# A graph network with experts: the first ten chunks gathered from x and normalised in the ring

**Profiler page.** One profiled execution on the slowest core, in us unless ns is written; L12 is line 12 of the kernel. 1 busy time (PEld: TensorE's weight loads), 2 busy tenths in 40 slices (PEclk: granted clock), 3 DMA queues, 4 the chain that ended last, 5 costly groups with the idle time before them and its releaser, 6 DMA issues.

```text
span 1012.1 us, 23615 instructions
## 1 busy us (share of the span) xinstructions
PE 890.5 (88%) x5336; PEld 767.9 (76%) x5336; DVE 589.5 (58%) x1743; ACT 219.7 (22%) x323; POOL 644.5 (64%) x687
## 2 busy tenths in 40 slices
PE   1498897998988989798989899999999897999996
PEld 1386685877767868686877777788887787999996
DVE  6754454554544545244556665557655643789997
ACT  4011111111111112101121111113111113566562
POOL 3577777777777777377777777777777761022133
PEclk9989999999999999969999999999999998999999
DMA  8434546434446454233534445334443342554641
GB/s 255 132 113 120 189 119 193 117 116 146 120 116 229 122 145 116 61 108 111 147 106 121 148 116 150 116 115 116 120 116 112 111 153 81 171 176 133 185 139 28
DMA packets 75580, 133.86 MB, mean 132 GB/s; under 512 B 19165, under 2 KB 50939, under 8 KB 75433
## 3 DMA queue, kind: packets, MB, share of 16 engines
q0 software_dynamic: 32320, 84.73, 29.1%
q1 hardware_dynamic: 35086, 40.89, 12.9%
q10 hardware_dynamic: 8027, 6.66, 2.1%
HBM read 113.10 MB, written 22.60 MB: 134 GB/s over the span
## 4 chain that ended last, share of the span: by engine, by line
PE 42%; POOL 21%; DMA 15%; issue 12%; DVE 6%; DVEq 2%; ACTq 1%; ACT 0%; SPq 0%; POOLq 0%
POOL ring L533 21%; PE bank L870 14%; DMA ring<-table,src_rows 13%; PE bank L904 10%; PE bank L1057 4%; PE bank L1058 4%; PE bank L1059 4%; PE bank L891 2%; DVE accum L1290 1%; DMA rows<-in_x 1%; DVE rows L1200 1%; ACTq L712 1%; PE bank L1066 1%; PE bank L893 1%; PE bank L1081 1%
## 5 line engine op out<-in xcount | busy, mean ns | idle before, releaser
L533 POOL DMA_INDIRECT ring<-table,src_rows x608 | 578.6, 952 | 208.1 <-issue 192.8
L870 PEld LDWEIGHTS bank<-hot,ring 128*128 128x128 f32 x2432 | 348.2, 199 | 153.5 <-DMA ring<-table,src_rows 114.6
L870 PE MATMUL bank<-hot,ring 128*128 128x112 f32 x2432 | 391.9, 290 | 71.5 <-DMA ring<-table,src_rows 54.5
L1290 DVE TENSOR_TENSOR accum<-bank,accum 128x224 f32 x626 | 245.1, 392 | 351.8 <-PE bank L870 315.9
L904 PE MATMUL bank<-weights,accum 128*128 128x256 f32 x1280 | 380.1, 394 | 1.5 <-DVE accum L1290 1.5
L904 PEld LDWEIGHTS bank<-weights,accum 128*128 128x128 f32 x1280 | 208.3, 196 | 8.3 <-DVE accum L1290 1.8
L1286 DVE TENSOR_SCALAR hot<-key_iota,key 128x112 f32<-128x112 f32 x626 | 182.5, 294 | 0.0
L583 POOL DMA_INDIRECT out<-y_out,slot_info x32 | 36.3, 1135 | 133.1 <-DVE y_out L1495 126.4
L648 ACT ACTIVATE turned_rows<-bank 128x256 f32<-128x256 f32 x40 | 15.4, 384 | 411.4 <-PE bank L882 393.7
L666 ACT ACTIVATE accum<-empty_rows 128x2048 f32<-128x2048 f32 x37 | 70.8, 1914 | 85.3 <-PE bank L904 47.5
L1057 PE MATMUL bank<-slot_hi,w_hi 128*128 128x392 f32 x128 | 44.4, 347 | 1.2 <-DVE slot_lo L1501 1.2
(11 more groups left out here) (184 smaller groups left out, 695.5 us busy)
## 6 DMA issues: line engine op xcount, KB each, us to landing
until_experts<-table SPq DMA_DIRECT2D x1280, 1.0 KB
until_experts<-table ACTq DMA_DIRECT2D x1024, 1.0 KB
w_raw<-in_L_ffn_w SPq DMA_DIRECT2D x16, 1024.0 KB, 6.6
ring<-table,src_rows POOLq DMA_INDIRECT x608, 2.9
dispatched<-empty_rows SPq DMA_DIRECT2D x16, 393.5 KB
weights<-in_L_gnn_W SPq DMA_DIRECT2D x4, 1024.0 KB, 7.4
slot_rows<-dispatched SPq DMA_DIRECT2D x8, 392.0 KB
slot_res<-dispatched SPq DMA_DIRECT2D x8, 392.0 KB
```

The costliest lines, as they stand in the source:

```text
L533: pool.indirect_dma_start(ring[:, q, :], None, table[l], bass.IndirectOffsetOnAxis(ap=src_rows[:, c:c + 1], axis=0),).then_inc(L[l]["slot" ...
L870: last = nc.tensor.matmul(chunk_sum[c % SUMS][:, h, :], rows_in[:, h * 128:(h + 1) * 128], hot[:, c % HOTS, :], start=True, stop=True)
L1290: return V.tensor_tensor(at, chunk_sum[u % SUMS].rearrange("c h (r n) -> c h r n", r=R), at, ALU.add)
```

**Old kernel.**

| what | value |
|---|---|
| time, median of 3 runs | 1017.22 us (1015.88 to 1017.85) |
| the profiled execution's own time | 1013.82 us |
| its span in the trace | 1012.1 us |
| mean granted TensorE clock | 0.964 of full speed |
| PE (TensorE) busy | 890.5 us, 88% |
| POOL (GpSimd) busy | 644.5 us, 64% |
| DVE (VectorE) busy | 589.5 us, 58% |
| ACT (ScalarE) busy | 219.7 us, 22% |
| gathers into the ring (POOL, L533) | 608, 952 ns each, 578.6 us |

**Reference program.**

```python
def _rgcn_layer(x, W, self_w, b, src, dst, edge_type, num_nodes):
    xW = jnp.einsum('ni,rio->rno', x, W)
    msg = xW[edge_type, src]
    agg = jax.ops.segment_sum(msg, dst, num_segments=num_nodes)
    return agg + x @ self_w + b

h = relu(_rgcn_layer(layernorm(x), W1, ...))
x = x + _rgcn_layer(h, W2, ...)
x = x + ffn(layernorm(x))      # 8 experts of 256 -> 1024 -> 256, one expert a token, limited capacity
```

**Change tried.** Chunks 0 to 9 of layer 0 are gathered from x itself, before the table is there. VectorE takes the statistics of these ten ring buffers, ScalarE normalises them in place, and TensorE waits for that instead of for the DMA. The list of sources is loaded, cast, turned and copied ahead of the destinations and the types. Of the 20 blocks of node rows ScalarE normalises eight, GpSimd none (it had three). The clearing of `accum` is split in two, the identity matrix is made first, TensorE runs two times 12 filler matmuls ahead of the first chunk, and four of the five chunks that SyncE fetches have other numbers.

```diff
-SINGLE = (58, 118, 178, 238, 298)
+SINGLE = (66, 126, 184, 242, 298)
-POOL_ROWS = (3, 11, 19)
+ACT_ROWS = (2, 5, 7, 10, 12, 15, 17, 19)
+RAW = 10
...
 # GpSimd
             pool.drain().then_inc(rest_zero, 1)
+            pool.memset(ident[:, :], 0.0)
+            pool.drain()
+            pool.affine_select(out=ident[:, :], ...)
+            pool.drain().then_inc(consts, 1)
...
-            pool.wait_ge(norm_ready, 1)
-            for k in POOL_ROWS:
-                pool.tensor_scalar(f_rows[:, k, :], x_rows[:, k, :], mean[0][:, k:k + 1], inv_std[0][:, k:k + 1],
-                                   ALU.subtract, ALU.mult).then_inc(rows_ready_p, 1)
-            def gather(l, c, q):
+            def gather(l, c, q, at=None):
                 pool.indirect_dma_start(
-                    ring[:, q, :], None, table[l],
+                    ring[:, q, :], None, table[l] if at is None else at,
...
                     if n == 0:
                         pool.wait_ge(src_ready, 1)
-                        pool.wait_ge(S["table_in"], (6 if l == 0 else NK) * 16)
+                        if l == 1:
+                            pool.wait_ge(S["table_in"], NK * 16)
                         pool.sem_inc(S["claimed"], 1)
+                    elif l == 0 and n == RAW:
+                        pool.wait_ge(S["table_in"], 6 * 16)
                     elif n >= RING and n % CLAIM == 0:
...
-                    gather(l, c, n % RING)
+                    gather(l, c, n % RING, io["x"] if l == 0 and n < RAW else None)
 # ScalarE
-            for j, name in enumerate(("dst", "edge_type_8", "src")):
+            in_order = ((2, "src"), (0, "dst"), (1, "edge_type_8"))
+            for j, name in in_order:
...
-            act.wait_ge(edges_in, 9 * 16)
-            for j in range(3):
+            for j, name in in_order:
+                act.wait_ge(edges_in[j < 2], (6 if j < 2 else 3) * 16)
...
-            act.wait_ge(var_ready, 1)
-            nc.scalar.activation(norms[:, 0, 3, :], norms[:, 0, 2, :], ACT.Sqrt).then_inc(std_ready, 1)
-            act.wait_ge(edges_turned, 3)
+            act.wait_ge(edges_turned, 1)
+            for t in range(EDGE_TILES):
+                nc.scalar.activation(by_tile(t, src_rows[:, :]), turned_tile(t, bank[6]), ACT.Copy)
+            act.drain().then_inc(src_ready, 1)
+            act.wait_ge(edges_turned, 3)
...
-            for t in range(EDGE_TILES):
-                nc.scalar.activation(by_tile(t, src_rows[:, :]), turned_tile(t, bank[6]), ACT.Copy)
-            act.drain().then_inc(src_ready, 1)
-            act.wait_ge(consts, 1)
-            nc.scalar.activation(accum[:, :, :, :]..., zeros..., ACT.Copy).then_inc(L[0]["zeroed"], 1)
+            act.wait_ge(consts, 2)
+            clear_half(0)
+            act.wait_ge(var_ready, 1)
+            nc.scalar.activation(norms[:, 0, 3, :], norms[:, 0, 2, :], ACT.Sqrt).then_inc(std_ready, 1)
+            act.wait_ge(norm_ready, 1)
+            for k in ACT_ROWS:
+                nc.scalar.activation(f_rows[:, k, :], x_rows[:, k, :], ACT.Identity, bias=norms[:, 0, 5, k:k + 1],
+                                     scale=inv_std[0][:, k:k + 1]).then_inc(rows_ready_a, 1)
+            act.drain()
+            clear_half(1).then_inc(L[0]["zeroed"], 1)
...
+            act.wait_ge(var_ready, 2)
+            nc.scalar.activation(norms[:, 1, 3, 0:RAW], norms[:, 1, 2, 0:RAW], ACT.Sqrt).then_inc(std_ready, 1)
+            act.wait_ge(norm_ready, 2)
+            for n in range(RAW):
+                nc.scalar.activation(ring[:, n, :], ring[:, n, :], ACT.Identity, bias=norms[:, 1, 5, n:n + 1],
+                                     scale=inv_std[1][:, n:n + 1]).then_inc(rows_ready_a, 1)
 # TensorE
+            pe.wait_ge(consts, 2)
+            pe.wait_ge(norm_ready, 2)
+            keep_busy(WHILE_STARTING)      # 12
             pe.wait_ge(starts, 1)
             nc.tensor.matmul(starts_bank, ones[0:1, 0:P], start_row[:, :], start=True, stop=True)\
                 .then_inc(starts_wide, 1)
+            keep_busy(WHILE_STARTING)
...
+                    elif l == 0 and c < RAW:
+                        pe.wait_ge(rows_ready_a, len(ACT_ROWS) + c + 1)
 # VectorE
+            def negative_mean(ln):
+                V.scalar_tensor_tensor(ln[:, 5, :], ln[:, 0, :], -1.0, ln[:, 6, :], ALU.mult, ALU.mult)
+                dve.drain().then_inc(norm_ready, 1)
...
-            dve.drain().then_inc(norm_ready, 1)
+            negative_mean(norms[:, 0])
             for k in range(NK):
-                if k not in POOL_ROWS:
+                if k not in ACT_ROWS:
                     normalise(0, k).then_inc(rows_ready, 1)
-            dve.wait_ge(consts, 1)
+            for n in range(RAW):
+                dve.wait_ge(L[0]["slot"][n], 16)
+                V.bn_stats(stats[:, n, :], ring[:, n, :])
+            ring_norms = norms[:, 1, :, 0:RAW]
+            for step in range(6):
+                norm_step(ring_norms, stats[:, 0:RAW, :], step, var_ready, std_ready, 2)
+            negative_mean(ring_norms)
+            dve.wait_ge(consts, 2)
```

More of the change, by code:

```diff
@@ L130 @@
 PICK_STEP, COUNT_STEP = 4, 6
-WHILE_CHOOSING, WHILE_LOADING = 14, 32
+WHILE_CHOOSING, WHILE_LOADING, WHILE_STARTING = 14, 32, 12
 def routing_chunk(j, step):
@@ L285, in build @@
         gate_sum_bank = bank[0][:, D - EXPERTS:D]
-        edges_in, gate_in, bias_in, gnn_bias_in = sem("edges_in"), sem("gate_in"), sem("bias_in"), sem("gnn_bias_in")
+        edges_in = [sem(f"edges_in{j}") for j in range(2)]
+        gate_in, bias_in, gnn_bias_in = sem("gate_in"), sem("bias_in"), sem("gnn_bias_in")
         single_src_in = sem("single_src_in")
@@ L300, in build @@
         rows_ready = sem("rows_ready")
-        rows_ready_p = sem("rows_ready_p")
+        rows_ready_a = sem("rows_ready_a")
         norm_ready = sem("norm_ready")
@@ L344, in rows_normalised @@
         def rows_normalised(eng, k):
[L346 to L349, removed]
+            by_act = sum(row < k for row in ACT_ROWS)
+            eng.wait_ge(rows_ready, k - by_act)
+            if by_act:
+                eng.wait_ge(rows_ready_a, by_act)
         def fetched(chunks, l, i):
@@ L436, in _ @@
                 if i < H:
-                    sp.wait_ge(consts, 1)
+                    sp.wait_ge(consts, 2)
                     sp.wait_ge(L[0]["hot"], 1)
@@ L495, in _ @@
             pool.drain().then_inc(rest_zero, 1)
+            pool.memset(ident[:, :], 0.0)
+            pool.drain()
+            pool.affine_select(out=ident[:, :], in_=ident[:, :], compare_op=ALU.not_equal, fill=1.0, base=0,
+                               pattern=[[-1, 128]], channel_multiplier=1)
+            pool.drain().then_inc(consts, 1)
             pool.memset(empty_rows[:, :, :], 0.0)
-            pool.memset(ident[:, :], 0.0)
             pool.memset(tri[:, :], 1.0)
@@ L506, in _ @@
             pool.drain()
-            pool.affine_select(out=ident[:, :], in_=ident[:, :], compare_op=ALU.not_equal, fill=1.0, base=0,
-                               pattern=[[-1, 128]], channel_multiplier=1)
             pool.memset(empty_rows[:, :, 2 * D:2 * D + 1].bitcast(U32), NO_ROW)
@@ L599, in _ @@
         def _(act):
-            for j, name in enumerate(("dst", "edge_type_8", "src")):
+            in_order = ((2, "src"), (0, "dst"), (1, "edge_type_8"))
+            for j, name in in_order:
                 at = (CHUNKS - 1) * P
                 act.dma_start(edges_i[0:EDGE_ROWS, j, :, :],
-                              io[name][0:at].rearrange("(q t e) -> q t e", t=EDGE_TILES, e=P)).then_inc(edges_in, 16)
+                              io[name][0:at].rearrange("(q t e) -> q t e", t=EDGE_TILES, e=P)).then_inc(edges_in[j < 2], 16)
                 for half in range(P // LAST_EDGES):
                     act.dma_start(edges_i[EDGE_ROWS:EDGE_ROWS + 1, j, 0, half * LAST_EDGES:(half + 1) * LAST_EDGES],
-                                  io[name][at:E].rearrange("(q e) -> q e", q=1)).then_inc(edges_in, 16)
-            act.wait_ge(edges_in, 9 * 16)
-            for j in range(3):
+                                  io[name][at:E].rearrange("(q e) -> q e", q=1)).then_inc(edges_in[j < 2], 16)
+            for j, name in in_order:
+                act.wait_ge(edges_in[j < 2], (6 if j < 2 else 3) * 16)
                 place = float(BEFORE) if j == 0 else 0.0
@@ L627, in _, with clear_half @@
             last.then_inc(edges_copied, 1)
-            for t in range(EDGE_TILES):
-                nc.scalar.activation(by_tile(t, src_rows[:, :]), turned_tile(t, bank[6]), ACT.Copy)
-            act.drain().then_inc(src_ready, 1)
-            act.wait_ge(consts, 1)
-            nc.scalar.activation(accum[:, :, :, :].rearrange("c h r n -> c (h r) n"),
-                                 zeros[:, None, 0:WIDE].to_broadcast([128, H * R, WIDE]), ACT.Copy)\
-                .then_inc(L[0]["zeroed"], 1)
+            def clear_half(h):
```

(15 more changed lines are left out.)

**Effect.** New time over old: 0.9963, so close to no change.

| what | before | after |
|---|---|---|
| time, median of 9 runs each, on the same chips | 1015.88 us | 1012.08 us (1010.52 to 1014.5) |
| ratio of the times | | 0.9963, 95% interval 0.9949 to 0.9978 |
| the profiled execution's own time | 1013.82 us | 1011.77 us |
| its span in the trace | 1012.1 us | 1010.0 us |
| mean granted TensorE clock | 0.964 | 0.957 |

The change makes the kernel 3.8 us faster, between 2.2 and 5.2 us by the interval. The forecast was 1009 us.

A forecast was written before the change was run, and what follows sets the result against it. The prediction took POOL's gathers to bound both graph layers. The twenty-first gather at 49 us against 57.75 gains 8.7 us, passed to the end, with PE's lag made up: 1009 us, between 1003.5 and 1014.5 in 8 of 10 cases.

The forecast's parts named there:

- What bounds the kernel: Both graph layers: POOL (GpSimd) sets them, issuing 304 gathers each at one per 1.25 us (0.95 busy, 0.30 issue).
- What takes back the head start: Start of layer 0: statistics on VectorE's chain start PE (TensorE) at 44.5 us, 6.5 us later; gather twenty-one waits.
- Its size: Twenty-first gather of layer 0: issued at 49 us against 57.75, so POOL gains 8.7 us.
- The tenth gather: Layer 0's start: lands about 29 us; statistics 0.34 us and steps to the deviation 3.0 us then end at 32.5.
- from TensorE's start to the gather that waits for the fifth chunk's sum: Layer 0: the twenty-first gather waits for the fifth chunk's sum, some 4.5 us after PE's start.
- The first gather: Layer 0: source rows come right behind the casts, at about 12.4 us; ten gathers at 1.3 us end near 26.
- The table: Layer 0's start: lands near 30.5 us, with VectorE doing 12 rows and ScalarE 8; gathers 11 to 20 end near 43.
- TensorE's spare time: Layer 0: PE, some 13% to spare, lags by about 10 us and gets that back within the layer.
- The other way that it named: Layer 0: PE's spare time isn't real, PE sets the layer, its 6.5 us delay gives 1024 us; chance of slower 0.07.
- The step that failed: From layer 0 to the end: moving the gathers forward moves layer 0's end, and layer 1 behind it; gain 8.7 us.

**Why the prediction was right, and where its sum was too large.**

**What bounds the kernel.** The prediction held that GpSimd's gathers, one in 1.25 us, set layer 0, and that moving them forward moves the end. This is the main cause of the result, and it is shown: the kernel became 3.8 us faster because the gathers of layer 0 go out earlier, the twenty-first by 7.0 us. With the early gathers alone taken out the kernel took 1017.17 us (before 1015.52 in the same comparison), so the reordered start is worth nothing by itself. With the early gathers in, and the statistics of the ring left out, the twenty-first gather was 11.5 us ahead of the kernel before and the time was 1005.53 us. The change lies between: 7.0 us ahead, 1012.08 us. TensorE's start does not order these times: it was 0.9 us earlier than before without the early gathers, 0.7 us earlier without the statistics and 7.4 us later with the change.

**What takes back the head start.** The prediction held that the statistics of the ring delay the first chunk on TensorE, and that a full ring then stops the gathers. This too is shown. With the change TensorE starts 7.4 us later than before (45.41 against 38.05 us), and GpSimd stands still for 5.85 us ahead of its twenty-first gather. Without the statistics TensorE starts at 37.37 us and that stop is gone.

**Its size.** The prediction reckoned 8.7 us at the twenty-first gather, the traces show 7.0 and 7.1. Two terms were too small. The tenth gather was taken to land about 3 us behind its issue, at 29 us. In the chain of waits after it takes 5.62 us, while the stores of the table are also under way:

```profile
24.44 5.62 DMA ring<-in_x,src_rows
30.09 0.43 DVE stats L1245
```

And from TensorE's start to the gather that waits for the fifth chunk's sum it took 5.3 us instead of 4.5. The first gather at 12.78 us (12.4 forecast) and the ten gathers at 1.3 us each held. The table landed at 32.35 us instead of 30.5, which cost nothing here, because the twenty-first gather waited for TensorE and not for the gathers ahead of it. The forecast of 1009 us also started from 1017.22 us, the median of three runs; nine runs gave 1015.88 us, and 8.7 us less than that is 1007.2 us. So 1.3 us of the nearness to 1012.08 us is luck.

**TensorE's spare time.** The prediction held that TensorE, starting later, makes up its lag within layer 0. The other way that it named was that TensorE sets the layer, so that the kernel ends at 1024 us. It does make it up: chunk 41 was added 2.6 us ahead of the kernel before, chunk 161 already 7.1 us. What ended the idle time of PE shows it as well. From 45 to 105 us, PE waited for gathers before and after like this (us in total, times, longest):

```profile
PE bank L870 <- DMA ring<-table,src_rows: 5.7, 12, 1.5
```

```profile
PE bank L899 <- DMA ring<-table,src_rows: 1.4, 1, 1.4
```

From 165 us on the sums are alike (6.2 and 5.4 us up to 225).

**The step that failed: all of it reaches the end.** The prediction passed the head start on to the end one for one. Of 7.0 us at the twenty-first gather the timed runs show 3.8 us (2.2 to 5.2), and 2.7 us (1.0 to 4.3) when repeated. The traces show where it went in single executions: 0 to 1.0 us in the last chunks of layer 0; 0.7 and 0.9 us between there and the first gather of layer 1; 1.5 and 1.8 us from the last gather to the last sum of layer 1; and about 2 us in the experts against the first trace of before, 1 us against a second one. At the end of layer 1 the path was not the one that the prediction had for the whole kernel. TensorE lay 11.8 and 12.0 us behind the last gather with the change (10.2 and 8.5 us before), waited for no gather from 780 us to its last sum, and so set the end of the layer itself. It was at 1.2 GHz for 6.8 us there in all four traces with early gathers (three of the change, one of them with more filler at the experts, and the one without the statistics), and for 0 to 3.4 us in the four without (three of the kernel before, and the change without its early gathers).

The changeover between the layers shows another such loss. In the first pair of traces the store of the last rows was issued 5.87 us earlier than before, but the first gather of layer 1, which the kernel holds back until all rows have landed, came only 4.93 us earlier: from that store to the gather it took 4.37 us instead of 3.43. The profile puts this idle time to issue and does not name the landing that ended it. Before and after:

```profile
424.44 0.34 ACTq L656 DMA_DIRECT2D table<-rows  x1
...
427.87 0.94 POOL L533 DMA_INDIRECT ring<-table,src_rows  x1 [14.89 <-issue]
```

```profile
418.57 0.34 ACTq L676 DMA_DIRECT2D table<-rows  x1
...
422.94 0.94 POOL L533 DMA_INDIRECT ring<-table,src_rows  x1 [16.89 <-issue]
```

In the experts, work that came 4.0 us earlier met a clock that returned to its upper level only 0.8 us earlier, so that the first expert's matmuls ran at half the clock for 10 us instead of 7. The Trainium skill, "TensorE: Matmul & The Clock Gate", Part 1 (The HAM clock gate), says that "the default state is throttled, and activity releases the throttle"; the first trace of the change and that of the kernel before agree, as the clock fell after TensorE had been idle for 2.7 and 2.8 us ahead of the first expert and rose again under its matmuls. The longer stretch at the lower level does not go with the early gathers, though: it was 10.2 us in both traces of the change and with the early gathers taken out, and 6.8 us in both traces of the kernel before and with the statistics left out.

**What stays open.** The loss at the end of layer 1 came with the early gathers in every trace, so it most likely belongs to the change; why the clock there is at its lower level for longer, and how much of the loss that makes, no run shows. For the other losses it is not settled whether they belong to the change or to the executions: the one in layer 0's last chunks was gone in the second trace, and the one at the first expert does not follow the early gathers. Nor do the times say whether the whole loss grows with the head start. Of 11.5 us, 10.0 us (7.7 to 13.3) were measured at the end by the times, but 8.3 us by the two traces; with the gathers 1.3 us behind, the kernel was 1.65 us slower. The change itself falls short by 3.2 and 4.3 us, and a single kernel's executions spread over 4 to 7 us. An attempt to hold the clock up to the first expert with 15 more filler matmuls gave 1012.2 us for the change and 1021.93 us for the kernel before, but TensorE then stopped for 1.9 to 4.9 us of its own issue time, so it tells nothing of the clock.

**What to carry to other kernels.**

When a queue of gathers sets the pace, an early start is worth only what the consumer lets through: find the first gather that waits for a free buffer, and reckon from the start of the consumer, for each microsecond that the new work delays the consumer comes off the head start. Here the ten statistics on VectorE's chain, with the steps and waits behind them, cost 4.5 us of it. Ask also at the end of each stage who is last: here the gathers set layer 0, but TensorE set the end of layer 1, and the head start shrank there. In a kernel whose executions spread by 4 us or more, a gain of a few microseconds needs repeated traces before its losses are put down to a place.

**What the hardware showed that was not expected.**

- Fifteen more filler matmuls in front of the experts did not simply fill idle time. TensorE needed 2.4 to 2.9 us from the last filler to the first transpose, though the slots had landed 0.5 us after that filler, and in one kernel 4.91 us more in the middle of eight equal transposes. With 32 fillers the same passage was hidden behind a 4 us wait for the slots. A conditional jump lies between the last filler and the transposes, and the edit moves all code behind it. The Trainium skill, "Runtime: NRT & Kernel Launch", Instruction fetch mechanics, says that a taken branch whose target is not among the pages at hand has to wait for a fetch. The gaps behind the jump agree with that, but no run here shows the fetch itself; the 4.91 us among the transposes do not lie at a jump, and their cause is open.
- A gather on GpSimd costs 0.95 us and 0.30 us of issue almost everywhere, but some of those beside VectorE's work on the keys and the ten one-hot matrices took 1.04 to 2.24 us. That VectorE is the cause is not shown: in the kernel before, a gather at 37.66 us beside the same ten matrices took 0.95 us. Without early gathers the eleventh gather went out 1.3 us later than before, although the first was only 0.55 us late.
- The stretch at the lower clock at the first expert lasted 6.8 us in three and 10.2 us in the other three of six traces with 32 fillers, for the same work.
